# Cross attention with 64-channel heads: pairs of heads in row and column groups, and rounded projections in three passes

## The diff under test

The stage calls a new function, `wide_heads`, for all 8 batches in one turn. It takes pairs of heads: the two score products use 64 rows of the array each, the two values products 64 columns each, with the probabilities as the moving operand, so that the output comes out with channels on the partitions. The inverse sums are spread over the channels by a product with the identity. Context and weights for keys and values are split into a rounded part and the rest, both in the rounded 32-bit type, and each projection is low by high, high by high and high by low. Queries are projected for two batches at once. The value bias goes through the output weights into the row that is added at the end. Scores of a pair have two banks and no second pair of them, and side items have three banks.

```diff
+def wide_heads(nc, st, name, w, bias):
+    H, HD, PAIRS, T = 16, 64, 8, 3
+    T_BANK, O_BANK, SIDE, SIDES = 2, 4, 5, 3
+    K_RING = 4
...
+    for p in range(2, pairs):
+        items[p - 2][0].append(("k", p, 0))
+    for half in range(1, halves):
+        for t in range(T):
+            items[PER_HALF * half - 2 + t][1].append(("v", half, t))
+    for jj in range(1, B // 2):
+        for g in range(PER_HALF):
+            items[PAIRS * (2 * jj - 1) + 2 * g + 2][2].append(("q", jj, g))
+    for half in range(halves):
+        items[PER_HALF * (half + 1) + 2][1].append(("inv", half, 0))
+    for j in range(B):
+        items[PAIRS * (j + 1) + 4][2].append(("y", j, 0))
+        items[PAIRS * (j + 1) + 7][2].append(("turn_x", j, 0))
...
+                    elif kind == "k":
...
+                        for k in range(KT):
+                            high, low = r(k_high[:, k, m * P:(m + 1) * P]), r(k_low[:, k, m * P:(m + 1) * P])
+                            pe.matmul(st.ps[:, bank, 0:KEYS + 1], low, r(x_high[:, j % 2, k, :]), start=(k == 0), stop=False)
+                            pe.matmul(st.ps[:, bank, 0:KEYS + 1], high, r(x_high[:, j % 2, k, :]), start=False, stop=False)
+                            last = pe.matmul(st.ps[:, bank, 0:KEYS + 1], high, r(x_low[:, j % 2, k, :]), start=False, stop=(k == KT - 1))
...
+                    elif kind == "v":
...
+                            pe.matmul(st.ps[0:wide, bank, 0:VW], r(x_low[:, j % 2, k, at]), high, start=(k == 0), stop=False)
+                            pe.matmul(st.ps[0:wide, bank, 0:VW], r(x_high[:, j % 2, k, at]), high, start=False, stop=False)
+                            last = pe.matmul(st.ps[0:wide, bank, 0:VW], r(x_high[:, j % 2, k, at]), low, start=False, stop=(k == KT - 1))
...
+                def scores(p):
+                    j, m = divmod(p, PAIRS)
+                    pe.wait_ge(s.k_copied, p + 1)
...
+                        pe.wait_ge(s.exp_done, p)
+                    for i in range(2):
+                        group = slice(HD * i, HD * (i + 1))
+                        last = pe.matmul(pair_tile[:, i, :], qT[group, m, j % 2, :], kT[group, p % K_RING, :], start=True, stop=True, tile_position=(HD * i, 0))
+                    last.then_inc(s.scores_ready, 1)
...
+                def values(p):
...
+                    for t in range(T):
+                        for r in range(2):
+                            last = pe.matmul(o_tile[HD * r:HD * (r + 1), i * S:(i + 1) * S], vals[0:rows[t], half % 2, t, i * P + r * HD:i * P + (r + 1) * HD],
+                                             probsT[0:rows[t], p % 2, r, t * S:(t + 1) * S], start=(t == 0), stop=(t == T - 1), tile_position=(0, HD * r))
...
+                for p in range(last_slot + 1):
+                    if p < pairs:
+                        scores(p)
+                    for x in items[p][0]:
+                        on_the_side(x)
+                    if 0 <= p - 1 < pairs:
+                        turn(p - 1)
+                    for x in items[p][1]:
+                        on_the_side(x)
+                    if 0 <= p - 2 < pairs:
+                        values(p - 2)
+                    for x in items[p][2]:
+                        on_the_side(x)
...
-               ("a4bv", 1024, row("L1_xattn_bv")), ("a4bo", 256, row("L1_xattn_bo"))]
+               ("a4bv", 8, col("L1_xattn_bv")), ("a4bo", 256, row("L1_xattn_bo"))]
...
-    attention(nc, st, "l1x", 16, 64, True, weights(st, "a4"), bias=bias)
+    wide_heads(nc, st, "l1x", weights(st, "a4"), bias)
```

More of the change, by code:

```diff
@@ L1525, in _, with sb, wait_side, on_the_side @@
                         outputs(j - 1)
+def wide_heads(nc, st, name, w, bias):
+    H, HD, PAIRS, T = 16, 64, 8, 3
+    rows = [min(KROWS, KEYS - t * KROWS) for t in range(T)]
+    T_BANK, O_BANK, SIDE, SIDES = 2, 4, 5, 3
+    K_RING = 4
+    PER_HALF = PAIRS // 2
+    VW = PER_HALF * P
+    pairs = B * PAIRS
+    halves = 2 * B
+    items = {p: [[], [], []] for p in range(-3, pairs + 2 * PAIRS)}
+    for p in range(2, pairs):
[11 more added lines that the diff above has]
+        items[PAIRS * (j + 1) + 7][2].append(("turn_x", j, 0))
+    last_slot = max(p for p in items if any(items[p]))
+    front = [("q", 0, g) for g in range(PER_HALF)] + [("k", 0, 0), ("k", 1, 0)] + [("v", 0, t) for t in range(T)]
+    side_order = front + [x for p in range(last_slot + 1) for part in items[p] for x in part]
+    place = {x: c for c, x in enumerate(side_order)}
+    side_bank = lambda x: SIDE + place[x] % SIDES
+    with ExitStack() as ctx:
+        def sb(n, shape, dt=F32):
+            return ctx.enter_context(nc.sbuf_tensor(f"{name}_{n}", shape, dt))
+        norm = all_batches(nc, ctx, st, f"{name}_heads")
+        qT = sb("qT", [P, PAIRS, 2, S])
+        kT = sb("kT", [P, K_RING, KEYS])
+        vals = sb("vals", [KROWS, 2, T, VW])
+        probs = sb("probs", [S, 2, 2, T * KROWS])
+        probsT = sb("probsT", [KROWS, 2, 2, T * S])
+        nmax = sb("nmax", [S, 2, 2])
+        rsum, rinv = sb("rsum", [S, 2, H]), sb("rinv", [S, 2, H])
+        rinv_wide = sb("rinv_wide", [S, 2, VW])
+        o_sb, o_norm = sb("o_sb", [P, 2, PER_HALF * S]), sb("o_norm", [P, 2, PAIRS * S])
+        bias_rows = sb("bias_rows", [S, D])
+        k_high, v_high = sb("k_high", [P, KT, PAIRS * P]), sb("v_high", [P, KT, PAIRS * P])
+        k_low, v_low = sb("k_low", [P, KT, PAIRS * P]), sb("v_low", [P, KT, PAIRS * P])
+        x_high, x_low = sb("x_high", [P, 2, KT, KEYS + 1]), sb("x_low", [P, 2, KT, KEYS + 1])
+        r = lambda ap: ap.bitcast(F32R)
+        sems = ["probs_set", "bias_made", "bias_ready", "x_biased", "q_ready", "q_copied", "k_ready", "k_copied", "v_ready", "v_copied",
+                "scores_ready", "max_ready", "exp_done", "turned", "even_copied", "odd_copied", "values_done", "o_copied",
+                "inv_ready", "inv_widened", "inv_spread", "o_ready", "y_added", "spare_set", "k_high_set", "k_low_set", "v_high_set", "v_low_set", "x_high_set", "x_low_set"]
+        with stage_sems(nc, sems + NORM_SEMS) as s, nc.Block() as block:
+            x_b = lambda j: st.X[:, j, :]
+            pair_tile = st.ps[0:S, 0:2, 0:KEYS]
+            turned_tile = lambda i: st.ps[0:KROWS, T_BANK + i, 0:T * S]
+            o_tile = st.ps[:, O_BANK, 0:PER_HALF * S]
+            def wait_side(pe, x):
+                if place[x] < SIDES:
+                    return
+                kind, n, part = side_order[place[x] - SIDES]
+                if kind == "q":
+                    pe.wait_ge(s.q_copied, PER_HALF * n + part + 1)
+                elif kind == "k":
+                    pe.wait_ge(s.k_copied, n + 1)
+                elif kind == "v":
+                    pe.wait_ge(s.v_copied, T * n + part + 1)
+                elif kind == "inv":
+                    pe.wait_ge(s.o_ready, n + 1)
+                elif kind == "y":
+                    pe.wait_ge(s.y_added, n + 1)
+                else:
+                    pe.wait_ge(s.x_stored, n + 1)
+            @block.gpsimd
+            def _(pool):
+                pool.tensor_copy(r(x_high[:, :, :, KEYS]), st.head_mask[64].unsqueeze(1).to_broadcast([P, 2, KT])).then_inc(s.spare_set, 1)
+                pool.tensor_copy(r(x_low[:, :, :, KEYS]), st.head_mask[64].unsqueeze(1).to_broadcast([P, 2, KT])).then_inc(s.spare_set, 1)
+                pool.memset(probs[:], 0.0).then_inc(s.probs_set, 1)
+                pool.wait_ge(s.bias_ready, 1)
+                for j in range(B):
+                    pool.tensor_tensor(norm.resid[:, j, :], x_b(j), bias_rows[:], ALU.add).then_inc(s.x_biased, 1)
+                for half in range(halves):
+                    j, u = divmod(half, 2)
+                    pool.wait_ge(s.inv_ready, half + 1)
+                    if half >= 2:
+                        pool.wait_ge(s.inv_spread, half - 1)
+                    pool.tensor_copy(rinv_wide[:, u, :].rearrange("q (h d) -> q h d", d=HD),
+                                     rinv[:, j % 2, u * PAIRS:(u + 1) * PAIRS].unsqueeze(2).to_broadcast([S, PAIRS, HD])).then_inc(s.inv_widened, 1)
+                    if u == 0 and j > 0:
+                        rstd_pool(pool, norm, s, j - 1)
+                rstd_pool(pool, norm, s, B - 1)
+            @block.tensor
+            def _(pe):
+                def on_the_side(x):
+                    kind, n, part = x
+                    bank = side_bank(x)
+                    wait_side(pe, x)
+                    if kind == "q":
+                        for i in range(2):
+                            m = 2 * part + i
+                            for k in range(KT):
+                                last = pe.matmul(st.ps[:, bank, 2 * i * S:2 * (i + 1) * S], w.q[:, k, m * P:(m + 1) * P], st.XT[:, k, 2 * n:2 * n + 2, :],
+                                                 start=(k == 0), stop=(k == KT - 1))
+                        last.then_inc(s.q_ready, 1)
+                    elif kind == "k":
+                        j, m = divmod(n, PAIRS)
```

(221 more changed lines are left out.)

## The computation

```python
q = (query @ Wq + bq).reshape(b, s, 16, 64)          # 8 x 100 tokens, Wq 256 x 1024
k = (key @ Wk + bk).reshape(b, 361, 16, 64)          # key = value = the context
v = (value @ Wv + bv).reshape(b, 361, 16, 64)
logits = jnp.einsum('bshd,bShd->bhsS', q, k) / sqrt(64)
weights = jax.nn.softmax(logits, axis=-1)
attn = jnp.einsum('bhsS,bShd->bshd', weights, v).reshape(b, s, 1024)
return attn @ Wo + bo
# in the caller: x = _layernorm(x + this)
```

## The kernel as it stood

| what | before |
|---|---|
| median time of three runs | 2917.1 us |
| the profiled execution: own time, span | 2927.39 us, 2925.6 us |
| TensorE / VectorE / ScalarE / GpSimd busy, whole span | 2419.8 / 1556.0 / 1125.6 / 553.8 us |
| stretch 640 to 1095 us (this stage) | TensorE 422.80, VectorE 178.47, ScalarE 128.40, GpSimd 60.14 us busy; granted clock 0.95 |
| stretch 664 to 864 us (inside the first turn) | TensorE 196.37 of 200 us, granted clock 0.98 |
| stretch 864 to 880 us (between the turns) | TensorE 3.88 of 16 us, granted clock 0.67 |
| maxima of two heads, 100x722, in the layer 0 cross attention | 909 ns |
| exponential of one head, 100x361 | 558 to 563 ns, and 0.19 us for its sum |

### Its profile

The page is one execution under the profiler, slowest core; times in us unless marked ns, Lnnn a source line. Parts: engine busy times, 40 slices in busy tenths (PEclk is TensorE's granted clock), DMA queues, the critical chain, the costliest instruction groups (busy, mean ns, idle before and its releaser), DMA issues. The chain is left out here.

```text
span 2925.6 us, 44232 instructions
## 1 busy us (share of the span) xinstructions
PE 2419.8 (83%) x15232; PEld 1906.1 (65%) x15232; DVE 1556.0 (53%) x3417; ACT 1125.6 (38%) x3043; POOL 553.8 (19%) x786
## 2 busy tenths in 40 slices
PE   5799546669979985787978686979997899699997
PEld 3466322236756765787967333869996466499997
DVE  3566649963443443475556642445554456455555
ACT  4566245522322321352310122433432266455553
POOL 0200119961101103320033211000002322100000
PEclk8899779889989997898988887989997899699998
DMA  2000022210000003413400001422220000133331
GB/s 98 9 2 2 29 90 73 70 44 1 1 1 1 1 1 97 105 36 138 158 37 0 16 0 40 124 73 100 98 71 24 11 8 3 40 110 108 109 103 55
DMA packets 57455, 152.70 MB, mean 52 GB/s; under 512 B 16913, under 2 KB 31861, under 8 KB 55234
## 3 DMA queue, kind: packets, MB, share of 16 engines
q1 hardware_dynamic: 57286, 150.51, 16.3%
HBM read 139.00 MB, written 11.50 MB: 51 GB/s over the span
## 5 line engine op out<-in xcount | busy, mean ns | idle before, releaser
L1898 PE MATMUL ps<-l1a_zc,tables_sb 128*128 128x400 f32 x256 | 109.0, 558 | 96.5 <-POOL l1a_zc L1827 59.7
L1898 PEld LDWEIGHTS ps<-l1a_zc,tables_sb 128*128 128x128 f32 x256 | 47.3, 203 | 158.2 <-POOL l1a_zc L1827 88.2
L553 ACT ACTIVATE l1x_probs<-ps,l1x_nmax 100x361 f32<-100x361 f32 x128 | 72.0, 563 | 202.8 <-DVE l1x_nmax L641 202.8
L1838 POOL TENSOR_TENSOR l1a_dbx<-l1a_dx,l1a_rows 128x400 f32<-128x400 f32 x128 | 130.2, 1051 | 7.2 <-DMA l1a_rows<-l1a_rows_spilled 5.2
L2246 DVE TENSOR_TENSOR l3f_act_out<-l3f_act_out,l3f_gates 128x800 f32<-128x800 f32 x80 | 79.4, 993 | 82.4 <-ACT l3f_act_out L2202 82.4
L641 DVE TENSOR_REDUCE l1x_nmax<-ps 100x1 f32<-100x361 f32 x128 | 68.1, 532 | 94.3 <-PE ps L447 93.8
L2250 DVE TENSOR_TENSOR l3f_hg_low<-l3f_act_out,l3f_hg_high 128x800 fp32r<-128x800 f32 x80 | 79.5, 993 | 62.9 <-ACT l3f_hg_high L2208 62.9
L2090 PE MATMUL ps<-l3f_x_high,l3f_w_high 128*128 128x400 f32 x320 | 111.7, 349 | 0.0
L2089 PE MATMUL ps<-l3f_x_high,l3f_w_low 128*128 128x400 f32 x320 | 111.1, 347 | 0.3 <-DVE l3f_w_low L2180 0.3
L2091 PE MATMUL ps<-l3f_x_low,l3f_w_high 128*128 128x400 f32 x320 | 111.0, 347 | 0.0
L2090 PE MATMUL ps<-l3f_hg_high,l3f_w_high 128*128 128x400 f32 x320 | 110.2, 344 | 0.0
(11 more groups left out here) (643 smaller groups left out, 6728.4 us busy)
## 6 DMA issues: line engine op xcount, KB each, us to landing
l3f_landing<-l_ffn_units SPq DMA_DIRECT2D x40, 513.0 KB, 3.5
l3f_gates<-l3f_gates SPq DMA_DIRECT2D x40, 400.0 KB, 3.5
l2x_a_taps<-l2x_taps_spread SPq DMA_DIRECT2D x8, 1912.5 KB
l2f_landing<-l_ffn_units SPq DMA_DIRECT2D x17, 771.0 KB, 4.2
l1a_rows<-l1a_rows_spilled SPq DMA_DIRECT2D x32, 400.0 KB, 3.4
l1f_gates<-l1f_gates SPq DMA_DIRECT2D x16, 800.0 KB, 4.1
l1f_positions<-l1f_bd SPq DMA_DIRECT2D x16, 621.9 KB
l1f_landing<-l_ffn_units SPq DMA_DIRECT2D x16, 512.0 KB, 3.3
```

The costliest lines, as they stand in the source:

```text
L553: act.activation(probs[:, n % n_probs, i, 0:nk], scr, ACT.Exp, bias=nmax[:, j, h:h + 1], accum_out=rsum[:, j, h:h + 1]).then_inc(s.exp_don ...
L1838: pool.tensor_tensor(dbx[:, n % BUFS, :], dx[:, j, m, :], rows[:, g % RING, 0, :], ALU.mult).then_inc(s.dbx_ready, 1)
L1898: pe.matmul(y_bank(m), st.ident, zc[:, n % DONE, :], start=(i == 0), stop=(i == NS - 1)).then_inc(s.sum_done, 1)
```

## Timing with the edit

New time over old: 0.9693, so faster.

The changed kernel took 2831.92 us (median of 4 runs, 2823.22 to 2840.09) beside 2918.1 us for the kernel before: a ratio of 0.9693, with a 95% interval of 0.9670 to 0.9716, so 3.1% faster.

A forecast was written before the change was run, and what follows sets the result against it. TensorE was taken to set the stage's pace: 97 us real saving, plus 8 from queries and 12 from the seam between turns, less 15 of costs, net 102 us off 2918.1, forecast 2815 us, between 2788 and 2846.

The forecast's parts named there:

- That is 115 us of busy time; 97 of it is real: TensorE in this stage: scores, values and projections save 115 us busy, 97 after allowing for overlapping lines.
- the gain of the pairs: Two heads side by side on TensorE: scores to 54 us and values to 42, so 45 and 43 us less.
- one common sixth: Overlap allowance: lines' busy times add to about 500 us, TensorE shows 423, so 97 of 115 us saved is real.
- The seam: Between the old stage's two turns of batches: running all in one turn gives 12 us back.
- Projections and queries: Rounded passes for keys and values save 13 and 14 us busy; wider query projections give 8 us back.
- Costs: Spreading inverses, bias product, splitting weights ahead of the first pair and a lower clock there take 15 us.
- The chain: Scores, maxima and exponentials of a pair, sharing one pair tile, run in sequence for about 3.2 us a pair.
- one slot in four near it: TensorE's about 5 us of work a pair fills the wait; perhaps one slot in four is near 3.2 us.
- the strongest way to slower: Filling fails, TensorE works only after 3.2 us: 7.6 us a pair, stage 506, kernel 2970 us; slower had chance 0.03.

## Looking back

### Why the prediction was right, and where it was wrong

The forecast was 2815 us, between 2788 and 2846; it was 2831.9. The direction, the range and the main mechanism (time saved on TensorE is saved at the end) hold; the gain was too large, 102 us against 94 in the stage and 86 between the medians, and its parts were further off than their sum.

**The main cause.** TensorE sets the pace of this stage (busy 330 of 333 us in its steady part), and two heads side by side on its array took about 53 us off it: scores from 78.6 to 50.2 us and values products from 68.3 to 44.0, counted from the start of each product to the start of the next. With the scores of a pair put into one row group the stage was 37.0 us longer, with the values in one column group 30.9 us. The three rounded passes are next: with keys and values projected as plain f32 products again the stage was 28.3 us longer. Running the old function in one turn instead of two made its stage 23.0 us shorter. With all three parts undone the new function needed 462.5 us for the stage, beside 458.5 for the old one in two turns: what is left of it (one turn, exchanged operands, spread inverses, and half-array products that do not run side by side) brings nothing in sum.

**"That is 115 us of busy time; 97 of it is real": the step that failed.** The forecast took the gain of the pairs as 88 us from busy times (99.5 us for the old scores, 85.4 for the old values, less 54 and 42) and took one common sixth off everything for overlap, which leaves 74. Measured by starts, the pairs gave 52.7 us, 21 less. The busy time of a product contains a tail in which the next one already runs: an old head's scores showed 0.77 us in the timeline and held the engine 0.61. In the kernel before:

```profile
743.49 0.77 PE L447 MATMUL ps<-l1x_kT,l1x_q_pad 128*100 128x361 f32 x2
744.10 0.46 PE L467 MATMUL ps<-tables_sb,l1x_probs 100*121 100x100 f32 x3
```

For two heads that tail came to 0.33 us before (99.5 less 78.6 us, over 64 pairs) and to 0.07 us side by side (54.6 less 50.2), so most of it looked like a saving. The paired values were also put too low: 0.65 us and 42 us, against 0.74 us in the timeline and 47.2 busy, of which 44.0 held the engine. The Trainium skill, page "Trainium Kernel Development and Optimization", section "Performance Expectations", calls matmul busy time a bad metric for how near a kernel is to its roofline, because matmuls are pipelined; here the lines agree, with 99.5 us busy for scores that held the engine for 78.6.

**What no term of the sum named** is the change of layout. Half-height scores in one row group hold 88.5 us, where the same columns at full height held 78.6, and with the scores issued twice the second set cost 0.61 us of the 0.78 of the first: 0.18 us a visit, 11 us over 64 pairs. The surplus sits at the ends of a visit: with the scores of a pair in one row group, the first of four records held 0.38 us, the last 0.39 and the others 0.30. The values in one column group show a like surplus: the first of twelve records held 0.137 us, the last 0.177 and the others 0.086, which is 0.14 us a visit, 9 us in all. A part of the price stands in other rows: the product ahead of a visit holds the engine longer too, as the last value pass ahead of the values products, 0.32 us where the pass before it held 0.23. Some 88 of the visits follow a full-array product, which makes 8 us more (an estimate from 0.09 us each). The first pass of a key projection behind the scores held 0.27 us and the others 0.17, but the first value pass behind full-array transposes also held 0.31 beside 0.23, so how much of that is the layout stays open. The Trainium skill, page "TensorEngine Tiling (Array Packing)", section "Tiling Modes", says that changing the tiling mode drains the engine. These runs agree, with 0.18 us for each of the 64 visits of the scores; that a drain is what fills this time was not measured by itself.

**The seam.** "The seam between the two turns 12": the old kernel in one turn took 23.0 us less for the stage. The forecast counted the idle 12 us alone. Around them TensorE worked at a granted clock of 0.50 (its lower level, 1.2 GHz of 2.4): the last output projection ahead of the gap held the engine 5.6 us without its waits, where others held 3.5, and the first queries behind it 6.7 us, where others held 3.6. That makes 5 us. The other 6 are small waits where each turn ends and small differences at both ends of the stage, which no run took apart.

**Projections and queries.** 27 us busy (about 23 after the common sixth) were forecast, 19.6 came between the two kernels by starts, and 28.3 when the passes alone were taken out. Both are near; of the 8.7 us between them, 5.1 are what the plain key projections lose right behind half-height scores (their first record held 0.41 us, in the old kernel mostly 0.30 to 0.36), 2.1 more are in the plain value projections. Queries: 8 forecast, 10.2 found.

**Costs.** 15 us were set aside; inverses (+6.4) and bias row (+5.9) make 12.3. The splitting of the weights cost TensorE nothing that shows, and the front became shorter: 1.7 us to the first product instead of 9.1, mostly since the old function first cleared a 121x6144 tile on GpSimd (5.2 us), ahead of the copy that TensorE's first product waited for.

**The chain.** "About 3.2 us a pair", with one slot in four near it: 17 of 63 slots lasted 3.2 to 3.4 us (the one below 3.25, from 793.04 to 796.29), the others 3.7 to 9.7, and TensorE waited 2.5 us for exponentials in the whole steady part. The chain itself took 3.0 us there, from the start of the scores to the end of the second head's sum at 796.08 us, close to the forecast. So the strongest way to slower, work only behind the chain, did not come about:

```profile
793.04 0.85 PE L1690 MATMUL ps<-l1x_kT,l1x_qT 64*100 64x361 f32 x4
...
793.94 0.91 DVE L1842 TENSOR_REDUCE l1x_nmax<-ps 100x2 f32<-100x722 f32 x1 [0.77 <-PE ps L1690]
...
794.88 0.56 ACT L1760 ACTIVATE l1x_probs<-ps,l1x_nmax 100x361 f32<-100x361 f32 x1 [2.72 <-DVE l1x_nmax L1842]
...
795.88 0.20 ACT L1760 ACTIVATION_READ_ACCUMULATOR l1x_probs<-ps,l1x_nmax 100x1 f32 x1
...
796.29 0.85 PE L1690 MATMUL ps<-l1x_kT,l1x_qT 64*100 64x361 f32 x4
```

The errors went both ways: pairs 21 us and projections 3 us too large; queries and costs 2 to 3 us each too cautious; and for all the rest, seam and front together, 12 us were forecast and 24 came (the transposes of tokens and probabilities, the output projection and the time to the first product). That the sum missed by 8 us only is in part luck.

### What to carry to other kernels

Where TensorE has no gaps, cost each kind of product from its start to the start of the next thing, not from busy times, and the parts will add: here three single costs of 28.3, 37.0 and 30.9 us summed to 460.5 us for a stage that measured 462.5. Pack small products into row or column groups, but count the visits to each layout (0.18 us each in the scores' own rows here, and 0.09 us more in the product ahead) and do as much as possible in one visit. A gap between two rounds of a stage costs more than its idle time: 23 us for 12 idle ones here, of which 5 are work at TensorE's lower clock ahead of the gap and behind it.

### What the hardware showed beyond that

- Two f32 products in different row groups ran fully side by side (0.61 us for both, as for one), and the whole gain was 1.76 instead of 2 (88.5 against 50.2 us) because of the layout visits: without their 11.4 us it is 77.1 against 38.8 us, 1.99. For column groups it was 1.71 (75.1 against 44.0 us).
- Exchanging the operands so that 64 columns are loaded and 100 streamed was no gain by itself: 0.086 us a record against 0.088 us for 100 loaded and 64 streamed; with the layout visits it was 75.1 us against 68.3.
- Three rounded passes beat one f32 product by 15 to 16% in the same surroundings: 71.7 against 85.4 us for 362 or 361 columns, 73.2 against 86.3 us for 512.
